# Where the next batch's LayerNorm, K/V and first queries stand in an attention kernel

## What was changed

In window 3 the LayerNorm of the next batch (`xs`, `xv`, `xn`, `T`, `xh`, `xl`) starts earlier and ends at iteration 5. K/V (`kv`) moves from iterations 8 and 9 to 6 and 7. The keys' normalisation (`ksq`, `kred`, `ky`, `kn`), the first query group (`Q` in halves `Qa`, `Qb`, with `sq`, `red`, `y`, `qn`) and the first of four key transposes (`kT`) move from the seam into iterations 7 to 9. At the seam the other three `kT` and `Vf` stand ahead of `Y`, and each queue's order changes with them. The first token half, `kst` and `AOl` now lie in Wst0, the query weights alternate between Wst0 and Wst1, `kT` uses other PSUM banks, and the loads' places and waits follow. `TQ` of a batch's first pair no longer waits for `ql_made`. The diff without its unchanged lines:

```diff
@@ -82,19 +82,20 @@
-    place("xtok0", [P, 4, D], offset=q)
...
+    place("xtok0", [P, 4, D], offset=w)
+    place("kst", [P, NT, 2, 2, DH], F32R, offset=w)
+    place("AOl", [P, 2, 8, P], F32R, offset=w)
...
-    place("AOl", [P, 2, 8, P], F32R, offset=w)
...
-    e0, e1 = place("EB0", [P, 2, S]), place("EB1", [P, 2, S])
+    e0 = place("EB0", [P, 2, S])
+    place("EB1", [P, 2, S])
...
-    place("kst", [P, NT, 2, 2, DH], F32R, offset=e1)
...
@@ -451,18 +452,20 @@
...
-        (2, "mid"): (("T", 0), ("T", 1)), (3, "end"): (("T", 2), ("T", 3)), (6, "pre"): (("T", 4), ("T", 5)),
-        (7, "mid"): (("T", 6), ("T", 7)), (8, "end"): (("kv", 0), ("kv", 1)), (9, "end"): (("kv", 2),)}
-ACT_X = {(0, "mid"): (("eh", 0),), (0, "end"): (("den1", 0), ("r0", 0), ("eh", 1)),
-         (1, "end"): (("xy", 0), ("hi_o", 0), ("hi_o", 1)), (2, "mid"): (("den0", 0),),
-         (2, "end"): (("xh", 0), ("xh", 1)), (3, "end"): (("xh", 2), ("xh", 3)), (4, "end"): (("xy", 1),),
-         (5, "end"): (("den1", 1), ("r0", 1)), (6, "end"): (("xh", 4), ("xh", 5)), (7, "mid"): (("den0", 1),),
-         (7, "end"): (("xh", 6), ("xh", 7))}
-DVE_X = {(0, "mid"): (("el", 0),), (0, "end"): (("ev1", 0), ("el", 1), ("xs", 0)), (1, "pre"): (("xv", 0),),
-         (1, "end"): (("rr", 0), ("lo_o", 0), ("lo_o", 1)), (2, "pre"): (("xn", 0), ("ev0", 0)), (2, "end"): (("xl", 0), ("xl", 1)),
-         (3, "end"): (("xl", 2), ("xl", 3), ("norm", 0)), (4, "end"): (("xs", 1), ("xv", 1)), (5, "pre"): (("xn", 1),),
-         (5, "end"): (("ev1", 1),), (6, "end"): (("xl", 4), ("xl", 5), ("rr", 1)), (7, "pre"): (("ev0", 1),),
-         (7, "end"): (("xl", 6), ("xl", 7)), (8, "end"): (("norm", 1),), (9, "end"): (("kvc", 0), ("kvc", 1))}
+        (2, "mid"): (("T", 0), ("T", 1)), (3, "end"): (("T", 2), ("T", 3)), (4, "end"): (("T", 4), ("T", 5)),
+        (5, "end"): (("T", 6), ("T", 7)), (6, "pre"): (("kv", 0), ("kv", 1)), (7, "mid"): (("kv", 2), ("Qa", 0)),
+        (8, "end"): (("Qb", 0),), (9, "end"): (("kT", 0),)}
+ACT_X = {(0, "mid"): (("eh", 0), ("xy", 0)), (0, "end"): (("den1", 0), ("r0", 0), ("eh", 1)),
+         (1, "end"): (("hi_o", 0), ("hi_o", 1)), (2, "mid"): (("den0", 0),), (2, "end"): (("xh", 0), ("xh", 1)),
+         (3, "mid"): (("xy", 1),), (3, "end"): (("xh", 2), ("xh", 3)), (4, "end"): (("xh", 4), ("xh", 5)),
+         (5, "end"): (("den1", 1), ("r0", 1), ("xh", 6), ("xh", 7)), (7, "mid"): (("den0", 1),), (7, "end"): (("ksq", 0),),
+         (8, "mid"): (("ky", 0),), (8, "end"): (("sq", 0),), (9, "mid"): (("y", 0),), (9, "end"): (("kTc", 0),)}
+DVE_X = {(0, "pre"): (("xs", 0), ("xv", 0)), (0, "mid"): (("el", 0),), (0, "end"): (("ev1", 0), ("el", 1)), (1, "pre"): (("xn", 0),),
+         (1, "end"): (("rr", 0), ("lo_o", 0), ("lo_o", 1)), (2, "pre"): (("ev0", 0),),
+         (2, "end"): (("xl", 0), ("xl", 1), ("xs", 1), ("xv", 1)), (3, "end"): (("xl", 2), ("xl", 3), ("norm", 0)),
+         (4, "pre"): (("xn", 1),), (4, "end"): (("xl", 4), ("xl", 5)), (5, "end"): (("ev1", 1), ("xl", 6), ("xl", 7)),
+         (6, "end"): (("rr", 1), ("kvc", 0), ("kvc", 1)), (7, "pre"): (("ev0", 1),), (7, "end"): (("kvc", 2), ("kred", 0)),
+         (8, "end"): (("norm", 1), ("kn", 0)), (9, "pre"): (("red", 0),), (9, "end"): (("qn", 0),)}
...
 def beside(table, it, where, steps):
@@ -514,7 +517,7 @@
     def wst_of(X):
...
-        return (1, b + 1) if dp == 2 else (0, 3 * b + (1, 2, 0, 3)[dp])
+        return 1 - dp % 2, 2 * b + dp // 2 + 1
...
     def q_bank(X):
...
@@ -523,7 +526,7 @@
     def kT_bank(i):
-        return (psV[:, 0], psV[:, 1], psS[1][:, 0], psS[1][:, 1])[i]
+        return (psT[:], psS[0][:, 0], psS[1][:, 0], psS[1][:, 1])[i]
...
     def x_bank(o):
...
@@ -540,21 +543,20 @@
         def _(sp):
             def x_load(b, half):
...
-                    if half:
-                        sp.wait_ge(e["q_made"], 16 * b - 4)
-                    else:
-                        sp.wait_ge(e["tq_made"], 16 * b)
+                    sp.wait_ge(e["q_made"], 16 * b - 4 * half)
...
             def w_load(b, dp):
-                X = 16 * b + 4 * dp
-                buf = 1 if dp == 2 else 0
-                if dp == 2:
+                buf = 1 - dp % 2
+                if dp == 0:
+                    sp.wait_ge(e["xT_made"], 8 * b + 4)
+                elif dp == 1:
+                    sp.wait_ge(e["xT_made"], 8 * b + 8)
+                    sp.wait_ge(e["kT_made"], 4 * b + 4)
...
-                    sp.wait_ge(e["xT_made"], 8 * b + 8)
-                elif X:
-                    sp.wait_ge(e["q_made"], X if dp != 3 else X - 4)
+                else:
+                    sp.wait_ge(e["q_made"], 16 * b + 4 * dp - 4)
...
             def eb_load(n):
@@ -562,9 +564,7 @@
-                elif n % 8 == 1:
-                    sp.wait_ge(e["kT_made"], 4 * b + 4)
-                else:
+                elif n > 1:
...
@@ -580,19 +580,18 @@
-                        if it == 0 and d == 1:
-                            w_load(b, 3)
-                        if it == 0 and d == 3 and b + 1 < B:
-                            w_load(b + 1, 0)
+                        if it == 0 and d < 2:
+                            w_load(b, d + 2)
+                        if it == 0 and d >= 2 and b + 1 < B:
+                            x_load(b + 1, 3 - d)
...
-                            w_load(b, 2)
...
-                        if it == 1 and d >= 2 and b + 1 < B:
-                            x_load(b + 1, 3 - d)
+                        if it == 4 and d == 3 and b + 1 < B:
+                            w_load(b + 1, 0)
...
                 def xt_load(t):
@@ -607,12 +606,12 @@
+                    if t == NT - 1 and b + 1 < B:
+                        w_load(b + 1, 1)
...
-                    if t == 2 and b + 1 < B:
-                        w_load(b + 1, 1)
...
@@ -652,7 +651,7 @@
-                    act.wait_ge(e["xT_made"], 8 * b + 8)
+                    act.wait_ge(e["tq_made"], 16 * b)
...
@@ -744,7 +743,10 @@
-                            steps.update(xy=lambda i: xy(b + 1, i), xh=lambda o: xh(b + 1, o))
+                            X = 16 * (b + 1)
+                            steps.update(xy=lambda i: xy(b + 1, i), xh=lambda o: xh(b + 1, o), ksq=lambda i: ksq(b + 1),
+                                         ky=lambda i: ky(b + 1), sq=lambda k: sq(X + k), y=lambda k: yy(X + k),
+                                         kTc=lambda i: kTc(b + 1, i))
...
@@ -758,12 +760,11 @@
-            for k in range(2):
-                sq(k)
-                yy(k)
+            sq(0)
+            yy(0)
...
-            for k in range(2, 4):
+            for k in range(1, 4):
...
@@ -773,23 +774,17 @@
-                if more:
-                    ksq(b + 1)
...
+                if more:
+                    for i in range(1, 4):
+                        kTc(b + 1, i)
...
-                if more:
-                    ky(b + 1)
-                    for k in range(2):
-                        sq(X + k)
-                        yy(X + k)
-                    for i in range(4):
-                        kTc(b + 1, i)
...
-                    if more and i in (1, 2):
+                    if more and i < 3:
...
@@ -848,8 +843,10 @@
-                    if X % 16 < 2:
+                    if X % 16 == 0:
...
+                    elif X % 16 == 1:
+                        pe.wait_ge(e["kT_copied"], 4 * b + 1)
...
@@ -863,7 +860,8 @@
             def TQ(n, c):
...
-                pe.wait_ge(e["ql_made"], 2 * n + c)
+                if n % 8:
+                    pe.wait_ge(e["ql_made"], 2 * n + c)
...
@@ -873,7 +871,6 @@
-                        pe.wait_ge(e["kT_copied"], 4 * b + 2)
...
@@ -918,9 +915,8 @@
             def kT(b, i):
...
+                if i == 1:
...
-                    pe.wait_ge(e["ev_made"], 16 * b)
-                    pe.wait_ge(e["den_made"], 16 * b)
...
@@ -937,8 +933,8 @@
-                    if t and more:
-                        pe.wait_ge(e["kT_copied"], 4 * b + 8)
+                    if more:
+                        pe.wait_ge(e["kT_copied"], 4 * b + 6 + t)
...
@@ -954,6 +950,8 @@
+                elif more:
+                    pe.wait_ge(e["kT_copied"], 4 * b + 8)
...
@@ -975,7 +973,9 @@
-                            steps.update(T=lambda o: T(b + 1, o), kv=lambda i: kv(b + 1, i))
+                            X = 16 * (b + 1)
+                            steps.update(T=lambda o: T(b + 1, o), kv=lambda i: kv(b + 1, i), kT=lambda i: kT(b + 1, i),
+                                         Qa=lambda k: Q(X + k, 0), Qb=lambda k: Q(X + k, 1))
...
@@ -994,13 +994,12 @@
-            for k in range(2):
-                Q(k, 0)
-                Q(k, 1)
-            Vf(0)
+            Q(0, 0)
+            Q(0, 1)
...
-            for k in range(2, 4):
+            Vf(0)
+            for k in range(1, 4):
...
@@ -1010,15 +1009,13 @@
-                    Q(X, 0)
-                    Q(X, 1)
+                    for i in range(1, 4):
+                        kT(b + 1, i)
```

(39 more changed lines are left out.)

## What the kernel has to compute

```python
B, S, D, HEADS, DH = 4, 1024, 512, 16, 64
xn = ln(x, g_norm)
q = l2norm((xn @ Wq).heads()) * q_scale          # 16 heads
k, v = split(xn @ Wkv)                           # one head of keys and values, shared by all
k = l2norm(concat(nk, k)) * k_scale              # one "null" key and value from the condition
v = concat(nv, v)
sim = q @ k.T * 8 + rel_pos_bias                 # causal
out = softmax(sim) @ v
x = x + ln(out @ Wout, g_out)
x = x + moe(x)                                   # logits x @ wt.T choose 2 of 8 experts per token
```

## Where the time went without the edit

| what | value |
| --- | --- |
| time, median of 3 runs | 2459.38 us (2458.93 to 2460.22) |
| the profiled execution's own time | 2461.63 us |
| its span in the profile | 2459.9 us |
| TensorE busy | 2179.0 us (89%) |
| VectorE busy | 1359.3 us (55%) |
| ScalarE busy | 892.6 us (36%) |
| mean granted TensorE clock | 0.935 |

### Its profile

How to read it: one execution, slowest core, us unless ns; L and a number is a source line. 1 busy time by engine, 2 the same in 40 slices (tenths; PEclk the granted TensorE clock), 3 DMA queues, 4 the chain that set the end, 5 groups by cost and what they waited for, 6 DMA issues and landing times. The chain is left out here.

```text
span 2459.9 us, 30647 instructions
## 1 busy us (share of the span) xinstructions
PE 2179.0 (89%) x10478; PEld 1495.6 (61%) x10479; DVE 1359.3 (55%) x2633; ACT 892.6 (36%) x1418; POOL 173.5 (7%) x205
## 2 busy tenths in 40 slices
PE   3468998988999898999898999995899999999998
PEld 2256666676666576666577666564786444444686
DVE  4735667674676765666756666667333222222466
ACT  2214555433555432545532455532111222222211
POOL 0300000000000000000000000002441000000254
PEclk9758999998999898999898999997999999999999
DMA  5215111024111015101113211013784222222476
GB/s 124 70 52 163 35 52 53 17 82 133 52 52 40 29 49 166 52 18 52 52 35 108 89 52 35 18 43 121 243 285 146 94 90 89 94 85 94 150 234 197
DMA packets 139069, 224.13 MB, mean 91 GB/s; under 512 B 19136, under 2 KB 68928, under 8 KB 136912
## 3 DMA queue, kind: packets, MB, share of 16 engines
q1 hardware_dynamic: 122256, 185.65, 23.2%
q0 software_dynamic: 10240, 33.56, 4.3%
q10 hardware_dynamic: 6464, 3.46, 0.6%
HBM read 142.87 MB, written 79.77 MB: 91 GB/s over the span
## 5 line engine op out<-in xcount | busy, mean ns | idle before, releaser
L841 PE MATMUL psV<-E,V 128*128 128x512 f32 (+3 forms) x1536 | 571.7, 508 | 0.0
L1050 DVE TENSOR_TENSOR E<-E,EB 128x1024 f32<-128x1024 f32 (+3 forms) x384 | 351.3, 954 | 163.8 <-ACT E L636 162.3
L636 ACT ACTIVATE E<-psS,negc 128x1024 f32<-128x1024 f32 (+1 forms) x320 | 317.3, 1023 | 239.4 <-PE psS L820 237.8
L841 PEld LDWEIGHTS psV<-E,V 128*128 128x128 f32 x1536 | 272.9, 195 | 193.1 <-issue 145.4
L820 PE MATMUL psS<-QT,KT 64*128 64x512 f32 (+3 forms) x2304 | 261.4, 364 | 1.1 <-DVE LG L1207 1.1
L1683 PE MATMUL m_G<-m_wgu,m_late 128*128 x576 | 259.1, 592 | 0.0
L1807 DVE TENSOR_TENSOR m_lh<-m_G,m_lh 128x256 f32<-128x256 f32 (+1 forms) x104 | 52.7, 507 | 358.7 <-ACT m_lh L1602 358.7
L820 PEld LDWEIGHTS psS<-QT,KT 64*128 64x128 f32 x2304 | 190.4, 191 | 66.4 <-issue 35.9
L858 PE MATMUL psQ<-Wst,xnTh 128*128 128x256 f32 x896 | 197.9, 319 | 1.1 <-DVE kvs L1147 0.6
L1602 ACT ACTIVATE m_lh<-m_G 128x256 f32<-128x256 f32 (+1 forms) x104 | 46.7, 449 | 393.0 <-PE m_G L1683 216.5
L858 PEld LDWEIGHTS psQ<-Wst,xnTh 128*128 128x128 f32 x896 | 154.8, 207 | 23.9 <-issue 15.8
(11 more groups left out here) (284 smaller groups left out, 3362.8 us busy)
## 6 DMA issues: line engine op xcount, KB each, us to landing
EB<-bias_rows SPq DMA_DIRECT2D x32, 1024.0 KB, 5.5
sorted_rows<-zero SPq DMA_DIRECT2D x4, 4608.0 KB, 22.8
m_xq<-sorted_rows SPq DMA_DIRECT2D x72, 256.0 KB, 2.7
expert_rows<-m_yo SPq DMA_DIRECT2D x72, 256.0 KB, 2.0
Wst<-wq_parts SPq DMA_DIRECT2D x16, 1024.0 KB, 8.5
xtok<-in_x SPq DMA_DIRECT2D x8, 1024.0 KB, 6.9
xt<-in_x SPq DMA_DIRECT2D x32, 256.0 KB, 2.8
x_rows<-y SPq DMA_DIRECT2D x32, 256.0 KB, 2.0
```

What stands on the lines that cost most here:

```text
L636: act.activation(E[:, F % 4, :, 0:w], psS[F % 2][:, :, 0:w], ACT.Exp, bias=sb["negc"][:]).then_inc(e["exp_made"], 1)
L841: ins = pe.matmul(psV[:, h, q - 512 * c:q - 512 * c + w], V3[:, j, DH * (1 - h):DH * (3 - h)], E[:, F % 4, h, at:at + w], start=False, sto ...
L1050: ins = dve.tensor_tensor(E[:, F % 4, :, at:at + w], E[:, F % 4, :, at:at + w], EB[n % 2][:, :, q - P * j:q - P * j + w], ALU.mult)
```

## On the chip

Slower: a run takes 0.55% more time than it did.

| what | before | after |
| --- | --- | --- |
| time, median of 4 runs each, same chip | 2459.75 us | 2473.86 us (2473.06 to 2475.57) |
| ratio, 95% interval | | 1.0055 (1.0043 to 1.0068) |
| span of the profiled execution | 2459.9 us | 2471.3 us |
| TensorE busy | 2179.0 us | 2199.0 us |
| mean granted TensorE clock | 0.935 | 0.925 |

The change makes the kernel slower, by about 14 us of time and 11.4 us of span. TensorE executes the same 10478 matmuls, and is busy 20 us longer with them at a lower clock.

What follows compares the result with a forecast made beforehand. TensorE was taken to bound the seam and last two head pairs, so only its idle time and half clock could be won: 44 us gained less 15 us in window 3, net about 29 us: 2430 us, range 2410 to 2455.

Steps and rivals of the forecast that it cites:

- 40 us to be won at the three seams: At the three seams, TensorE's waits for AOl, QT and LG and the clock behind them: 3 x (5 + 4.4 + 2 + 2) us.
- 4 us at the first batch's start: Ahead of the first batch, the QT wait goes as at the seams: 4 us won.
- 15 us to be paid in window 3: In window 3, new waits of K/V and first query half, clock included: 15 us lost, partly replacing 2.50 us idle.
- 5 us a batch for the stalls in window 3, clock included: Iterations 6 and 7: `kv` waits for the last xl, `Qa` for `kvc`; 5 us a batch lost with the clock.
- the bound of the last two pairs: Seam and last two head pairs: TensorE taken as the bound, busy 34.34 of 35.00 us before the seam.
- The gain at the seam: Each seam: AOl 5 us, QT 4.4 us, LG 2 us and the half clock 2 us won.
- The wait of the output projection for the low halves of the attention output (AOl): At each seam: up to 5.4 us behind VectorE's queue, nearly all to go; 5 us a seam won.
- the wait between the two halves of the first pair's query transposes (QT): At each seam and in the first batch: some 4.4 us, to go without the `ql_made` wait.
- the router logits' wait for VectorE (LG): At each seam: a wait of up to 3.7 us, to shrink by 2 us.
- The rival: Window 3: VectorE and ScalarE become the bound, half clock follows, 18 us a batch; seam waits half gone: 2485 us; chance 0.10.

## Afterwards

### Why the prediction was wrong

I had forecast 2430 us, faster by 29 us; the kernel took 2473.86 us where it had taken 2459.75. Laid beside the profiles, the forecast's terms came out so: 40 us to be won at the three seams were 33 us; 4 us at the first batch's start were a loss of 1.5 us; 15 us to be paid in window 3 were 35 us; windows 0 to 2, which had no term, cost 10.5 us; and from the last batch's window 3 on, also without a term, 2 us were won.

**The main cause.** The change lets the next batch's K/V projection start ahead of the value products in iteration 6 of window 3, where TensorE waits 3.15 us for the last low half of the normalised input. Behind that wait the granted clock is 0.50, and K/V's 72 matmuls take 15.42 us; they had taken 8.48 us in their old place, without a wait and at full clock. Three kernels show it, set against times of before between 2456.76 and 2457.35 us. With nothing but the value products put ahead of K/V, the kernel took 2423.64 us. With nothing but two copies moved ahead of the denominator on ScalarE's queue, the wait was 1.26 us, K/V took 8.10 us at full clock and the kernel 2428.36 us. With a long wait (2.98 us) put back into that kernel, K/V of the first batch took 15.41 us at half clock again, and the kernel 2456.93 us, the time of before. So the wait and the half clock behind it are why the gain did not come. In the changed kernel the longer window 3 cancels what the seams won, and the 14 us that it is slower are, by its profile, mostly the growth of windows 0 to 2, of which more below.

**The step that failed: 5 us a batch for the stalls in window 3, clock included.** Window 3 grew by 17.6 us, of which 6.0 us are work that came over from the stretch behind it (the first query group and the last part of K/V); the stalls and the clock were 11.6 us a batch. I had the two waits themselves, K/V for the last low half of the input and the first query half for the K/V copy, in the right places, and they measured 3.1 and 1.7 us, 4.8 us together, in place of 2.5 us that stood there before. What I mis-sized is what a wait does to the matmuls behind it: my 5 us left next to nothing for the clock. K/V alone lost 6.9 us by it (15.42 beside 8.48), and the value products behind K/V, at 0.66 of the clock, took 6.06 us where they take 4.04 us in the kernel with the short wait. That is more than the net: TensorE was busy 12.9 us longer in window 3, 6.0 us of moved work and 6.9 us of clock, because other stretches of the window lost less to half clock than before (0.89 for 0.83 in its first 30 us). The other 4.7 us are idle time, which also holds longer waits for VectorE in the first iterations. I had called TensorE the bound of the last two pairs from a stretch of 35 us in which it was busy for 34.34; that stretch starts 50 us into window 3, and ahead of it TensorE had been idle for 9.3 us.

**The wait had a reason that the change's own tables show.** K/V waits for the last low half of the normalised input, which VectorE makes from the high half that ScalarE writes. The denominator's copies and its reciprocal stand ahead of the last high halves in the same slot of ScalarE's queue and take 3.3 us. I named the last low half as what K/V waits for, and did not follow it back one engine further.

**The gain at the seam came, but for one term.** I put it at 13.4 us a seam; the seam is 17.1 us shorter, of which 6.0 us are moved work, so 11.1 us. The wait of the output projection for the low halves of the attention output (AOl) fell from 19.4 to 4.1 us in all, and the wait between the two halves of the first pair's query transposes (QT) went at the seams. The missing term is the router logits' wait for VectorE (LG): I let it shrink by 2 us a seam, and it stayed at 12.3 us in all. Ahead of the first batch the QT wait did not simply go: its 5.1 us became 3.3 us for the normalised queries and 1.2 us for QT, and the start won none of the 4 us.

**Another term missing: windows 0 to 2.** They grew by 1.5 us in the first batch and 3.1 us in the second, with a granted clock of 0.95 for 0.97, and by 10.5 us in all four, nearly as much as the span grew (11.4 us). In the kernel before with one line of the change alone, the wait of the first pair's query transposes taken out, they grew by 2.1 us behind a shorter first seam, though no instruction of them was touched. But the removed wait does not settle it: the variants of the changed kernel lack that wait too, and in the two without the long wait ahead of K/V the second batch's windows 0 to 2 took 206.82 and 207.09 us, where the changed kernel took 209.56 us and the one before 206.47 us. Why the clock is lower there was not isolated.

**The rival was near the truth, in part by luck.** I gave 0.10 to a slowdown in which stalls in window 3 are followed by half clock, 18 us a batch, with the seam's waits only half gone: 2485 us. The half clock came, at 11.6 us a batch; the seam won more than the rival let it. I put the stalls on VectorE and ScalarE being full. It was the order of ScalarE's work: the two copies moved ahead, with nothing taken off either engine, gave 2428.36 us, and with the first half's LayerNorm back in its later slots on VectorE the kernel still took 2463.95 us, with the same wait and the same half clock.

### What to carry to other kernels

Price a wait of TensorE by what stands behind it, not by its own length: 1.7 us more of waiting ahead of 72 short matmuls, once in each of three batches, cost 28.6 us. When work is drawn into an earlier slot, put something that is ready between its last producer and it, or follow its producers back through every engine's queue and move the copies it needs ahead of work that nobody waits for yet. Put trains of short matmuls where TensorE has been busy without a gap.

### What the runs showed of the hardware

The granted clock stood at half through 15.42 us in which TensorE was busy without a gap, with K/V's matmuls of 144 columns, and rose only after the value products of 512 columns had begun. That is the lower of the two levels, 1.2 and 2.4 GHz. In another kernel the same 72 matmuls behind a wait of 1.26 us ran at full clock throughout, 8.10 us. In a third, behind a wait of 2.98 us, they started at full clock in the second batch and fell to half 2 us later, with no gap of their own; there the fall came behind the wait and not in it. Once it had fallen, the clock did not rise again within these 72 matmuls in any run. The Trainium skill, "TensorE: Matmul & The Clock Gate", section "Why this matters for your kernels", warns of idle gaps between bursts of matmuls because the lower level returns behind them; the trace agrees, with 3.15 us of idle and 0.50 behind it. The same page of the Trainium skill, section "What's actually happening", says that activity releases the throttle; here TensorE was busy through 15.42 us of these matmuls without its release, and the measurement decides.
